# A Mamba block's scan inputs for states 9 to 11: both batches from copies scaled by ScalarE, in place of diagonals for the second batch

## The chip, the cores and the metric

One Trainium2 chip, eight cores, all running the same program on their own part of the data. No core talks to another. The metric is the device time of the slowest core in microseconds, the median of several runs. Unless said otherwise, times below are those of core 6, the slowest in the profiled execution, counted from the start of its span.

## What is computed

A decoder block on x of shape (16, 128, 256), each core with two of the sixteen batches (NB = 2): a Mamba mixer, then a WKV recurrence, then a feed-forward layer with ternary weights, each behind a layer norm and with a residual. The change lies in the scan of the mixer:

```python
def step(state, xs):
    dt_t, B_t, C_t, u_t = xs
    dA = jnp.exp(dt_t[:, :, None] * A[None])
    state = state * dA + (dt_t * u_t)[:, :, None] * B_t[:, None, :]
    y_t = jnp.einsum('bin,bn->bi', state, C_t)
    return (state, y_t)
...
y = (y + u * D) * jax.nn.silu(gate)
return y @ out_proj_w
```

There are 512 channels (i), 16 states (n) and 128 time steps. For each state n the kernel needs three things of shape channels x time: the decay exp(dt * A_n), the input dt * u * B_n, and after the scan the product with C_n, summed over n.

## The kernel before, in words

Channels lie in MT = 4 blocks of 128 partitions. A cell is one state of one block. Cells are gathered in 22 units, numbered k: units 0 to 3 are state 0, one block each; 4 to 7 are states 1 and 2 in halves; units 8 to 16 are states 3 to 11, one state each, all four blocks and both batches, 1024 columns; the tail goes by batch, with two states at once: p0 (unit 17: states 12, 13 of batch 0), l0 (unit 18: states 14, 15 of batch 0), p1 (unit 19: states 12, 13 of batch 1), and l1a and l1b (units 20 and 21: states 14, 15 of batch 1, two blocks each).

What each engine does for a unit:
- ScalarE writes the decays, one activation a cell (L631), into a ring of DECAYS = 5 buffers; for the tail into buffers of their own (tail_decay).
- The input of the scan has to be multiplied by B_n, a number for each time step. dtuT holds dt * u transposed, with time on the partitions, and b_col holds B as a column, so the product is one with a scalar for each partition. TensorE's transpose back to channels brings it in, in one of two ways (fill, L297 to L312). By diagonal: VectorE builds a 128x128 diagonal diag_b from the identity and b_col (L899 for both batches at once, L902 for one), and TensorE multiplies dtuT by it, for each block in two passes (L308). By copy: ScalarE scales all of dtuT of one batch into scan_in, 128x512 (scan_input, L572), and TensorE transposes it block by block in one pass (L311). Before the change states 1 and 2 go by diagonal for both batches, states 5 and 8 too (BOTH_BY_DIAGONAL), states 3, 4, 6, 7 and 9 to 11 by copy for batch 0 and by diagonal for batch 1, and states 12 to 15 by copy for both.
- VectorE scans the unit from PSUM (L857) into a state buffer, of which there are STATES = 6.
- GpSimd multiplies the states by C (L1044); VectorE does it for the last unit (L913).
- TensorE adds the product into PSUM, transposed (add_up, L321).

Every order is written out by hand, and each engine takes its instructions strictly in that order, so a wait holds up all that stands behind it. TensorE fills unit k, then adds up unit k - 5 (SUM_LAG); at units 12 and 15 a piece of the gate product (L334) stands between. A fill waits until the scan of the unit two before it has ended, since the fills go into a ring of two areas of PSUM. The end of its order is: fill p0, add up units 12 and 13, fill l0, add up 14 and 15, fill p1, add up 16, fill l1a and l1b, add up p0, residual(0) (L465, which waits for gate_ok), add up l0, the sums of the weights (L475), the transposes of the gated result (L330), add up p1, the output product (L456) and so on.

ScalarE's order in the loop over k is: decays of unit k, then the copies of all states up to that of unit k + 1. After unit 16 come the copies of states 12 and 13 of batch 0, eight tail decays, the copies of states 14 and 15 of batch 0, eight tail decays, the four copies of batch 1, and then a table load (L682), the gate's activation (L684), a table load (L685) and two activations of the WKV part.

The copies lie in a ring of INPUTS = 5 buffers: copy i of the list by_act waits until the fill of the unit that used copy i - 5 has ended. The diagonals lie in a ring of DIAGS = 4.

The functions that the change touches follow as they stand.

Of the kernel before, what the change touches and what calls it, by code (L numbers as in the profile page):

```python
# [40 lines left out]
SPLIT = 3  # L41
GATE_AFTER = [12, 15]
BY_BATCH = 4
SUM_LAG = 5
BOTH_BY_DIAGONAL = (5, 8)


def build_decoder(nc, x, ctxT, hid_w, gate_w, x_proj_w, dt_proj_w, out_proj_w, ffn_wT, ffn_b, vectors, out):
    NB, T, HID = x.shape
    INTER = dt_proj_w.shape[1]  # L50
    RANK = dt_proj_w.shape[0]
    NSTATE = (x_proj_w.shape[2] - RANK) // 2
# [28 lines left out]

    by_diagonal = [(n, b) for n in range(1, NSTATE - BY_BATCH) for b in range(NB) if n < SPLIT or b == 1 or n in BOTH_BY_DIAGONAL]
    by_act = [(n, 0) for n in range(SPLIT, NSTATE - BY_BATCH) if n not in BOTH_BY_DIAGONAL]
    by_act += [(n, b) for b in range(NB) for n in range(NSTATE - BY_BATCH, NSTATE)]
    DIAGS_ACT = NB
    assert DIAGS_ACT <= DIAGS
# [1011 lines left out]
```

## Time and profile before

| | us |
|---|---|
| median of 3 runs, slowest core | 84.3 (84.25 to 84.55) |
| the profiled execution's own time | 84.57 |
| its span, core 6 | 82.8 |
| spans of the eight cores | 81.6 to 82.8 |

| engine | busy us | share of the span |
|---|---|---|
| TensorE, matmuls (PE) | 75.3 | 91% |
| TensorE, weight loads (PEld) | 64.3 | 78% |
| VectorE (DVE) | 69.0 | 83% |
| ScalarE (ACT) | 61.0 | 74% |
| GpSimd (POOL) | 52.0 | 63% |

The scans of units 8 to 21 run from 31 to 63 us of the span. A busy share says how long an engine had work, not whether anything waited for that work. For that one reads the chain of waits (what was released last, step by step, back from the end) and then, engine by engine, the timeline with the idle time ahead of each instruction and what ended it. Pieces of the timeline overlap a little, as the engines are pipelined: the distance between two starts is what an instruction costs in a stream, and it is shorter than its duration. In the chain a piece starts where the one before ended.

### The profile page before, as it was taken

Reading aid. Unit: us, or ns where it says so; the run is one execution under the profiler, and the core shown is the slowest. Engines: PE = TensorE matmul, PEld = TensorE weight load, DVE = VectorE, ACT = ScalarE, POOL = GpSimd, SP = SyncE. Lnnn points to the kernel's source line nnn. Section 1 sums busy time; section 2 is a strip of 40 time slices with the busy share of each in tenths; the row PEclk is TensorE's granted clock in tenths of the full one; section 3 lists DMA queues with packets and bytes.
Section 4 is the critical chain, followed back from the end, with each engine's and each line's share of the span. In section 5 each row is a group of like instructions: output and inputs, shape, how many; then the busy total and the mean of one; then the engine's idle time right before and its main releaser. Section 6 shows DMA issues by size and latency. Waiting matters only on the chain.

```text
span 82.8 us, 1489 instructions; the slowest of 8 cores (81.6 to 82.8 us)
## 1 busy us (share of the span) xinstructions
PE 75.3 (91%) x520; PEld 64.3 (78%) x520; DVE 69.0 (83%) x117; ACT 61.0 (74%) x137; POOL 52.0 (63%) x44
## 2 busy tenths in 40 slices
PE   4979999988999789898999999999999999999750
PEld 4959854735688589797799989999989889898430
DVE  5089689788899889999999998998979552999960
ACT  2467897699999999999999999999903052363250
POOL 5405679905663999899999999899996000001500
PEclk9999999999999999999999999999999999999999
DMA  1997900000029999620000000000000000000003
GB/s 14 245 223 224 328 36 0 0 0 8 16 30 115 315 339 259 274 68 0 0 0 0 0 0 0 8 0 0 0 0 0 0 0 8 0 0 0 4 0 127
DMA packets 2631, 5.47 MB, mean 66 GB/s; under 512 B 432, under 2 KB 1344, under 8 KB 2496
## 3 DMA queue, kind: packets, MB, share of 16 engines
q1 hardware_dynamic: 2336, 4.98, 21.7%
q10 hardware_dynamic: 288, 0.39, 1.7%
q8 instruction: 4, 0.07, 0.4%
q14 instruction: 3, 0.02, 0.1%
HBM read 5.10 MB, written 0.28 MB: 65 GB/s over the span
## 4 chain that ended last, share of the span: by engine, by line
PE 69%; DVE 15%; issue 6%; DMA 4%; ACT 2%; DVEq 0%
PE psum L321 14%; PE psum L308 12%; PE psum L311 8%; DVE state L857 6%; PE psum L456 4%; PE psum L360 4%; DMA xin<-x 4%; PE psum L294 4%; PE psum L368 3%; PE psum L554 3%; PE psum L374 3%; PE psum L533 2%; PE psum L380 2%; PE psum L334 2%; DVE psum L839 2%
## 5 line engine op out<-in xcount | busy, mean ns | idle before, releaser
L1044 POOL TENSOR_TENSOR state<-state,c_rep 128x1024 f32<-128x1024 f32 (+1 forms) x17 | 34.8, 2061 | 2.2 <-DMA c_rep<-c_rows 1.4
L857 DVE TENSOR_TENSOR_SCAN state<-decay,psum 128x1024 f32<-128x1024 f32 (+1 forms) x13 | 25.3, 1949 | 1.0 <-PE psum L308 1.0
L631 ACT ACTIVATE decay<-dt,A_neg 128x254 f32<-128x254 f32 x48 | 20.2, 500 | 0.0
L308 PE MATMUL psum<-diag_b,dtuT 128*128 128x128 f32 x120 | 18.0, 279 | 0.8 <-DVE diag_b L902 0.4
L308 PEld LDWEIGHTS psum<-diag_b,dtuT 128*128 128x128 f32 x120 | 16.0, 191 | 2.2 <-DVE state L857 0.8
L321 PE MATMUL psum<-ident,state 128*128 128x128 f32 x120 | 15.6, 273 | 0.0
L321 PEld LDWEIGHTS psum<-ident,state 128*128 128x128 f32 x120 | 13.7, 141 | 1.3 <-issue 1.1
L311 PE MATMUL psum<-ident,scan_in 128*128 128x128 f32 x60 | 11.9, 274 | 0.6 <-DVE state L857 0.6
L572 ACT ACTIVATE scan_in<-dtuT,b_col 128x512 f32<-128x512 f32 x15 | 10.2, 715 | 0.0
L294 PE MATMUL psum<-ones 128*128 128x128 f32 x56 | 9.1, 322 | 1.0 <-DVE eps L750 1.0
L1052 POOL TENSOR_TENSOR x3b<-x,ffn_bias 128x256 f32<-128x256 f32 x2 | 1.5, 727 | 13.6 <-DVE x L957 13.6
L857 DVE TENSOR_TENSOR_SCAN state<-tail_decay,psum 128x1024 f32<-128x1024 f32 (+1 forms) x5 | 9.1, 1845 | 0.3 <-PE psum L311 0.3
L294 PEld LDWEIGHTS psum<-ones 128*128 128x128 f32 x56 | 8.5, 236 | 1.0 <-DVE eps L750 1.0
L311 PEld LDWEIGHTS psum<-ident,scan_in 128*128 128x128 f32 x60 | 7.6, 142 | 1.0 <-DVE state L857 1.0
L631 ACT ACTIVATE tail_decay<-dt,A_neg 128x254 f32<-128x254 f32 x16 | 6.6, 501 | 0.0
L694 ACT ACTIVATE z<-psum 128x256 f32<-128x256 f32 x4 | 1.3, 382 | 5.7 <-PE psum L330 5.7
L795 DVE SCALAR_TENSOR_TENSOR conv<-psum,vec,conv 128x254 f32<-128x254 f32 (+2 forms) x9 | 4.2, 479 | 1.0 <-ACT conv L600 0.7
L456 PE MATMUL psum<-w_out,z 128*128 128x256 f32 x16 | 4.0, 385 | 0.0
L334 PE MATMUL psum<-w_gate,xnT 128*128 128x512 f32 x8 | 3.9, 594 | 0.0
L1044 POOL TENSOR_TENSOR early<-early,c_rep 128x256 f32<-128x256 f32 x4 | 2.9, 730 | 1.4 <-DVE early L857 1.3
L1025 POOL TENSOR_SCALAR skipped<-u,vec 128x256 f32<-128x256 f32 x4 | 3.7, 947 | 0.0
L360 PE MATMUL psum<-xnT,w_hid 128*128 128x256 f32 x16 | 3.7, 384 | 0.0
(137 smaller groups left out, 119.6 us busy)
## 6 DMA issues: line engine op xcount, KB each, us to landing
c_rep<-c_rows SPq DMA_DIRECT2D x1, 1152.0 KB, 12.9
w_gate<-gate_w SPq DMA_DIRECT2D x1, 512.0 KB, 8.4
c_rep<-c_rows SPq DMA_DIRECT2D x1, 512.0 KB, 9.9
w_out<-out_proj_w SPq DMA_DIRECT2D x1, 512.0 KB, 13.7
w_x<-x_proj_w SPq DMA_DIRECT2D x1, 320.0 KB, 6.4
w_hid<-hid_w ACTq DMA_DIRECT2D x1, 256.0 KB, 4.4
w_hid<-hid_w SPq DMA_DIRECT2D x1, 256.0 KB, 4.6
w_dt<-dt_proj_w SPq DMA_DIRECT2D x1, 256.0 KB, 7.5
```

Source lines behind the costliest of these rows:

```text
L294: nc.tensor.matmul(psum[:, bank, HID:HID + P], ones[:, :], ones[:, :], start=True, stop=True)
L308: last = nc.tensor.matmul(to, dtuT[:, b, cols], diag_b[:, (made - 1) % DIAGS, :], start=True, stop=True)
L311: last = nc.tensor.transpose(to, scan_in[:, by_act.index((n, b)) % INPUTS, cols], ident[:, :])
L321: last = nc.tensor.matmul(psum[:, b, m * P:(m + 1) * P], unit_states(k)[:, i * T:(i + 1) * T], ident[:, :], start=False, stop=True, is_tra ...
L334: last = nc.tensor.matmul(psum[:, 2 + b, :], xnT[:, c, b * T:(b + 1) * T], w_gate[:, c, :], start=(c == 0), stop=(c == CT - 1))
L360: last = nc.tensor.matmul(psum[:, 2 + m, 0:TOK], w_hid[:, m, c, :], xnT[:, c, :], start=(c == 0), stop=(c == CT - 1))
L456: last = nc.tensor.matmul(psum[:, 2 + b, 0:HID], z[:, m, b * T:(b + 1) * T], w_out[:, m, :], start=False, stop=(m == MT - 1), skip_group_c ...
L572: nc.scalar.activation(scan_in[:, i % INPUTS, :], dtuT[:, b, :], ACT.Copy, scale=b_col[:, b, n:n + 1]).then_inc(in_act, 1)
L631: nc.scalar.activation(to, dt[:, m, :].rearrange("p (b t) -> p b t", b=NB)[:, :, 1:T], ACT.Exp, scale=A_neg[:, m, n:n + 1]).then_inc(decay ...
L795: nc.vector.scalar_tensor_tensor(acc[:, :, j:T], hid[:, :, 0:T - j], taps[:, tap:tap + 1], acc[:, :, j:T], ALU.mult, ALU.add).then_inc(con ...
L857: nc.vector.tensor_tensor_scan(unit_states(k), by.rearrange("p c t -> p (c t)"), source, 0.0, ALU.mult, ALU.add).then_inc(scan_ok, 1)
L1044: nc.gpsimd.tensor_tensor(s, s, cs, ALU.mult).then_inc(prod_ok, 1)
```

## The change

The list of copies, by_act, now has both batches of the states in the new constant BOTH_BY_ACT, 9, 10 and 11. The diagonals of batch 1 for these three states go. All else, the rings' sizes too, stays; the orders of the engines follow from the lists.

```diff
 BOTH_BY_DIAGONAL = (5, 8)
+BOTH_BY_ACT = (9, 10, 11)
...
-    by_diagonal = [(n, b) for n in range(1, NSTATE - BY_BATCH) for b in range(NB) if n < SPLIT or b == 1 or n in BOTH_BY_DIAGONAL]
-    by_act = [(n, 0) for n in range(SPLIT, NSTATE - BY_BATCH) if n not in BOTH_BY_DIAGONAL]
+    by_act = [(n, b) for n in range(SPLIT, NSTATE - BY_BATCH) for b in range(NB)
+              if n in BOTH_BY_ACT or (b == 0 and n not in BOTH_BY_DIAGONAL)]
+    by_diagonal = [(n, b) for n in range(1, NSTATE - BY_BATCH) for b in range(NB) if (n, b) not in by_act]
     by_act += [(n, b) for b in range(NB) for n in range(NSTATE - BY_BATCH, NSTATE)]
```

by_act starts as (3,0), (4,0), (6,0), (7,0), and goes on before with (9,0), (10,0), (11,0), (12,0), and after with (9,0), (9,1), (10,0), (10,1), (11,0), (11,1), (12,0). Counted from 0, (11,1) is copy 9 and takes the buffer of copy 4, (9,0). by_diagonal loses its last three entries.

## Rows read from the trace of the kernel before

**Rows 1.** The page: engines busy, and the chain that ended last, by engine.
```profile
PE 75.3 (91%) x520; PEld 64.3 (78%) x520; DVE 69.0 (83%) x117; ACT 61.0 (74%) x137; POOL 52.0 (63%) x44
...
PE 69%; DVE 15%; issue 6%; DMA 4%; ACT 2%; DVEq 0%
```

**Rows 2.** The chain in order of time: start us, us, what.
```profile
38.13 0.33 PE psum L311
...
42.99 0.87 PE psum L321 x8
...
43.86 0.11 PE psum L311
43.97 0.22 PE psum L308 x2
...
45.19 0.87 PE psum L321 x8
...
51.33 0.87 PE psum L311 x8
...
56.57 0.87 PE psum L311 x8
...
60.06 0.43 PE psum L465 x2
...
60.50 0.87 PE psum L321 x8
...
62.24 0.64 PE psum L330 x4
...
69.92 0.02 issue
69.95 0.39 ACT k_upd L701
```

**Rows 3.** A stretch by engine: PE, PEld, DVE, ACT, POOL busy; PEclk.
```profile
51.30:60.00 8.70, 8.70 (x82) 8.70 (x81) 8.37 (x5) 8.64 (x15) 8.42 (x5) 1.00 0.01 2
```

**Rows 4.** Timeline of ScalarE: start us, us, what, count; neighbouring ones are merged.
```profile
42.30 0.72 ACT L572 ACTIVATE scan_in<-dtuT,b_col 128x512 f32<-128x512 f32 x1
...
44.50 1.33 ACT L572 ACTIVATE scan_in<-dtuT,b_col 128x512 f32<-128x512 f32 x2
45.73 3.28 ACT L631 ACTIVATE tail_decay<-dt,A_neg 128x254 f32<-128x254 f32 x8
48.91 1.33 ACT L572 ACTIVATE scan_in<-dtuT,b_col 128x512 f32<-128x512 f32 x2
50.14 3.28 ACT L631 ACTIVATE tail_decay<-dt,A_neg 128x254 f32<-128x254 f32 x8
53.32 2.55 ACT L572 ACTIVATE scan_in<-dtuT,b_col 128x512 f32<-128x512 f32 x4
55.89 1.28 ACT L682 ACT_TABLE_LOAD   x1
57.19 1.03 ACT L684 ACTIVATE gate<-psum 128x1024 f32<-128x1024 f32 x1
```

**Rows 5.** Timeline of VectorE; in brackets the idle time before and its releaser.
```profile
42.94 0.26 DVE L902 TENSOR_SCALAR diag_b<-ident,b_col 128x128 f32<-128x128 f32 x1
43.11 2.27 DVE L857 TENSOR_TENSOR_SCAN state<-decay,psum 128x1024 f32<-128x1024 f32 x1
...
50.55 2.29 DVE L857 TENSOR_TENSOR_SCAN state<-decay,psum 128x1024 f32<-128x1024 f32 x1 [0.37 <-PE psum L308]
52.75 4.45 DVE L857 TENSOR_TENSOR_SCAN state<-tail_decay,psum 128x1024 f32<-128x1024 f32 x2
57.54 3.40 DVE L857 TENSOR_TENSOR_SCAN state<-tail_decay,psum 128x1024 f32<-128x1024 f32 x2 [0.33 <-PE psum L311]
```

**Rows 6.** Timeline of GpSimd; the second line is of a narrower window.
```profile
52.92 10.60 POOL L1044 TENSOR_TENSOR state<-state,c_rep 128x1024 f32<-128x1024 f32 x5 [0.28 <-DVE state L857]
...
59.92 3.60 POOL L1044 TENSOR_TENSOR state<-state,c_rep 128x1024 f32<-128x1024 f32 x2
```

## The prediction, made before the changed kernel was built or run

> **What bounds the kernel now.** I read the page first: TensorE is busy 91% of the span and carries 69% of the chain that ended last, VectorE 15%, ScalarE 2% [rows 1]. By these shares taking work from TensorE should pay, and giving it to ScalarE (74% busy) should be free. Shares are means, though, so I went on to the chain in order of time. Every piece from 38.13 us, where TensorE waited for a scan, to 69.92 us, where ScalarE's k_upd takes over, is TensorE's, one piece ending where the next begins [rows 2]. In that stretch the product of unit 14 (state 9) starts at 43.86 and ends at 45.19, so a unit with one batch from a diagonal costs 1.33 us: four pairs of 0.11 for a copy's transpose and 0.22 for the two passes of a diagonal's product. A unit with both batches from copies costs 0.87 (the eight pieces at 51.33, unit 17, which is p0) [rows 2].
>
> Then the other engines over the same stretch. ScalarE runs without a gap up to the table load after its last scan input [rows 4]: inputs and decays from before 42.30 until 55.89. VectorE waits for TensorE before two scans, 0.37 and 0.33 us [rows 5]. GpSimd starts unit 16's product at 52.92 after 0.28 us of idle and is then busy without a gap through unit 20, until 63.52 [rows 6]. So four engines run within a few tenths of one another, and the question is which has the slack to take what TensorE gives up. For ScalarE it can be read off. The last eight-piece fill but one, p1 (unit 19: states 12 and 13, second batch), starts at 56.57 [rows 2] and needs the second of the four inputs that start at 53.32. Four take 2.55 and one 0.72, so they start 0.61 apart: the second starts at 53.93 and ends at 54.65 [rows 4]. ScalarE is 1.92 us ahead there, and nowhere does it stand idle to catch up.
>
> **The change part by part.** *TensorE:* three units (14, 15, 16) go from 1.33 to 0.87: 3 x 0.46 = 1.38 us less, all on its chain [rows 2].
> *VectorE:* three diagonals of 128x128 go. One stands in the trace for 0.26 us, and the next scan begins 0.17 after it began (42.94, 43.11) [rows 5]; 0.5 us less in all. It can't be had in full, since unit 13's fill ends at 42.99 [rows 2] and its scan can start 0.1 later whatever VectorE does. Unit 16's scan starts some 0.9 us earlier.
> *GpSimd:* nothing is taken from it. Only its 0.28 us of idle can go [rows 6].
> *ScalarE:* three copies of 128x512 are added, at 0.61 us each in a running stream (two between 44.50 and 45.73) [rows 4]: 3 x 0.615 = 1.84 us, all ahead of the inputs and decays for the tail. This alone uses up the 1.92 us of lead.
> *The ring of five inputs* is the part that no row of before shows, since there the slots were always free. An input waits until the fill that used its slot five inputs ago has ended. With both batches in the list, state 11's second copy is input 9 and waits for input 4, state 9's first copy, which unit 14's fill reads. ScalarE reaches it at 42.30 + 3 x 0.615 = 44.14. Unit 14's fill still starts at 43.86, since nothing before it on TensorE changes, and ends at 43.86 + 0.87 = 44.73 [rows 2]. With 0.03 from a last matmul to ScalarE's start (69.92 to 69.95) [rows 2] the copy starts at 44.77: a wait of 0.63 us. Behind it in ScalarE's queue stand unit 16's decays, four inputs, sixteen tail decays and the four last inputs; all come later by 1.84 + 0.63 = 2.47. From both sides: nothing at all, if the slot is free in time, and 1.08 us, if the fill took 1.33 as before; I take 0.63, since the 0.87 is a row of the same eight transposes. The later waits of this kind (state 12 for the fill of 14, state 13 for that of 15) are met by 2 us or more before ScalarE comes.
>
> Whom does the 2.47 reach? Four consumers:
> - Fill of l0 (unit 18), reached by TensorE at 52.57: its second input, which ended at 50.24, is there at 52.71. Some 0.2 us of wait, hidden by what follows.
> - Scan of unit 18: needs all of the second eight tail decays, which ended at 50.14 + 3.28 = 53.42 [rows 4]; now 55.89. The scan began at 54.95 (52.75 and 2.20 later, by the distance from 50.55 to 52.75) [rows 5] and now begins at 55.98, 1.03 us later. It ends at 58.26, its product on GpSimd at 60.6.
> - Fill of p1: TensorE would be there at 55.2 to 55.5. The inputs end at 56.51 and 57.12 (54.65 + 2.47). One transpose goes ahead, the other seven start at 57.17; the first after a wait takes 0.33 (as at 38.13), six more 0.11 each [rows 2]: the fill ends at 58.16 instead of 57.44. **+0.72.** Behind it in TensorE's queue is all that is left: unit 16's sums, both l1 fills, the sums of the tail.
> - The gate: table load and gate activation follow the inputs, and residual(0) on TensorE waits for them. The gate ended at 57.19 + 1.03 = 58.22, now 60.69; residual(0) at 60.06 [rows 2] comes at 60.78. Hidden, by 0.05 us only.
>
> After 58.16 TensorE is again the chain: each piece follows the last, so 0.72 is carried to 69.92 and to the end. What could swallow it is a wait for another engine. The sums of unit 18, at 60.50, come to 61.22, and their product is ready at 60.6; the only other is the 0.2 us before the transposes at 62.24 (four take 0.44 otherwise), and those wait for a VectorE operation that itself waits for TensorE's sums, so it moves along [rows 2, 5]. So TensorE's 1.38 us is turned into idle time ahead of p1, and the kernel is later by 0.72. The profiled run took 84.57 us in all (span 82.8), 0.27 above the median of the runs, 84.3. On the span this is 82.8 + 0.7 = 83.5, on the profiled time 85.3, on the median **85.0 us**.
>
> The trace shows a diagonal at 0.17 to 0.26 us of VectorE against 0.61 us of ScalarE for a copy [rows 4, 5]. The Trainium skill, in "ScalarE: Activation LUTs", section "Rules for kernel authors", sends plain multiplications to VectorE and not to ScalarE, and so speaks against this change; by the rule alone, with each engine's time counted in full, ScalarE's 1.84 us for VectorE's 0.5 would make it slower by 1.3 us. The trace agrees in direction; with ScalarE's lead and the slot's wait counted, its rows give 0.72.
>
> **The rivals.** *No wait for a slot* (20%). If state 11's second copy starts at 44.14 after all, the second p1 input ends at 56.49 and the fill at 56.54 + 0.33 + 0.66 = 57.53: +0.1, **84.4 us**. For it: the margin is 0.6 us out of a sum of many steps, and any 0.3 us taken from ScalarE's stream brings the result near no change. Against it: the wait is written in the kernel, and both sides of it come from rows.
> *TensorE's gain gets through* (7%), the case on the other side. If p1's inputs were there when TensorE comes, at 55.2, it would run ahead until it meets GpSimd: unit 18's product, ready at 59.92 now, comes 0.28 earlier, at 59.64 [rows 6], and the sums start at 59.69 instead of 60.50, a gain of 0.81: **83.5 us**. It decides from 55.15 us for the second input; my sum has 57.12, and 56.49 without the slot's wait. For it speaks only that TensorE is the chain; against it the unbroken stream of ScalarE.
> *A larger delay* (10%): the gate or the late scan of unit 18 ends last. Residual(0) has 0.05 us of cover and unit 18's product 0.6, so an error of 0.5 us in ScalarE's stream goes straight into the end: **85.6 us**.
> *The clock falls* (3%). Between 42.99 and residual(0) TensorE would do nothing but transposes but for one gate product, with an idle stretch of about 1.4 us (0.6 of it behind one transpose) before p1. Its granted clock was 1.00 from 51.3 to 60.0, where all its work was transposes [rows 3], which speaks against. If the stretch from 57.17 to 62.1 ran at 1.2 instead of 2.4 GHz, its 4.9 us would double: **90 us**. The Trainium skill, in "TensorE: Matmul & The Clock Gate", section "Part 4: PE-mode transpose", says that the full clock doesn't engage for transposes, by which this case would be the rule and the stretch would cost those 4.9 us; the trace disagrees, with 1.00 over 8.7 us of them.
>
> **How the numbers follow.** The forecast has 60% (84.7 to 85.4 us), the rivals 20, 7, 10 and 3. The range from 84.2 to 85.6 leaves out the gain, the clock and half of the larger delay. Half a per cent, 0.42 us, is about what a measurement of this kernel can tell from no change. Faster by more has the third case's 0.07; within it are the first rival's 0.20 and a little of the forecast's low side, 0.22 in all; slower has 0.71.
>
> **What would show it.** ScalarE idle for about 0.6 us before a scan input at 44 to 45, released by TensorE's L311; its table load at 58.4 instead of 55.9; TensorE idle for 1 to 1.5 us before p1's fill, released by ScalarE's scan_in, and that fill near 57.2; units 14 to 16 filled in 0.87 us each; a scan of tail decays near 56.0 released by ScalarE; the granted clock at 1.00. I am wrong if ScalarE isn't what TensorE waits for at p1, or if the sums of the tail wait for GpSimd.

## The result, and the profile after

The changed kernel takes 85.43 us and the kernel before 84.28, medians of six executions each. The ratio leaves out the one execution of 87.47 us; the means of the others are 85.30 and 84.35 us. It is 1.0112, 95% interval 1.0084 to 1.0141, so the change costs 0.94 us. Forecast were 85.0 us and slower. Slow executions, nearly all with cores at a granted clock down to 0.82, are in no ratio; rows are read from cores at 0.99 to 1.00 alone, and the kernels without a ratio in the table (91.7 to 94.5 us) never had all eight cores there. All rows of this section are of core 6, the core of the rows of before, at 1.00.

One measure serves for nearly every kernel here: the stretch from the start of TensorE's first gate product (unit 12, ahead of all that changes) to the start of ScalarE's k_upd behind the tail. It leaves out the start of the kernel, where the cores differ by up to 1 us. Before, it begins here, in TensorE's timeline of core 6,

```profile
39.64 1.02 PE L334 MATMUL psum<-w_gate,xnT 128*128 128x512 f32 x2
```

and ends at 69.95 [rows 2]: 30.31 us, and 30.30 or 30.31 on all eight cores. After, it is 38.75 to 70.02 on core 6, 31.27 us, and 31.25 to 31.31 on the eight. The difference is 0.95 us. A check on it that also holds the start of the kernel is the mean span of all cores at a clock of 0.99 to 1.00, over all executions: 83.04 us against 82.09 (the kernel before, in the executions beside the first experiments), again 0.95 more.

The page of the changed kernel for core 6, busy times and the chain by engine, which answer to [rows 1]:

```profile
PE 74.9 (90%) x508; PEld 63.4 (76%) x508; DVE 67.9 (82%) x114; ACT 63.0 (76%) x140; POOL 51.9 (63%) x44
...
ACT 48%; PE 43%; issue 3%; DVE 2%; DVEq 0%
```

The busy times hardly moved: ScalarE from 61.0 to 63.0, VectorE from 69.0 to 67.9. The chain did: ScalarE's share went from 2% to 48%. Its chain in order of time (start us, us, what), against [rows 2]:

```profile
43.33 1.26 ACT scan_in L574 x2
44.60 1.59 ACT decay L633 x4
46.19 1.23 ACT scan_in L574 x2
47.42 3.19 ACT tail_decay L633 x8
50.61 1.23 ACT scan_in L574 x2
51.83 1.25 ACT tail_decay L633 x4
53.08 0.25 issue
53.33 1.69 ACT tail_decay L633 x4
55.02 1.23 ACT scan_in L574 x2
56.25 0.04 issue
56.30 0.98 PE psum L313 x7
57.28 0.87 PE psum L323 x8
58.16 0.87 PE psum L313 x8
59.03 0.87 PE psum L323 x8
59.90 0.66 PE psum L467 x2
```

Up to the second input of p1, at 56.25, every piece is ScalarE's (at the 0.25 us of "issue" its timeline has no gap); then TensorE takes over, which before had carried the chain from 38.13 us on. Two things differ from before in TensorE's part: p1's fill starts late, and residual(0) (L467) takes 0.66 us where it took 0.43. TensorE's, VectorE's and GpSimd's timelines of the same core show who waited (start us, us, engine, line, what, count, and in brackets the idle time before and its releaser):

```profile
38.75 1.02 PE L336 MATMUL psum<-w_gate,xnT 128*128 128x512 f32 x2
...
42.80 1.04 PE L313 MATMUL psum<-ident,scan_in 128*128 128x128 f32 x8
...
51.58 1.29 PE L313 MATMUL psum<-ident,scan_in 128*128 128x128 f32 x8
...
55.78 0.30 PE L313 MATMUL psum<-ident,scan_in 128*128 128x128 f32 x1 [1.16 <-ACT scan_in L574]
56.30 0.98 PE L313 MATMUL psum<-ident,scan_in 128*128 128x128 f32 x7 [0.22 <-ACT scan_in L574]
...
59.86 0.70 PE L467 MATMUL psum<-xin,ident 128*128 128x256 f32 x2
```

```profile
55.05 5.72 DVE L859 TENSOR_TENSOR_SCAN state<-tail_decay,psum 128x1024 f32<-128x1024 f32 x3 [1.87 <-ACT tail_decay L633]
```

```profile
57.42 5.91 POOL L1046 TENSOR_TENSOR state<-state,c_rep 128x1024 f32<-128x1024 f32 x3 [1.14 <-DVE state L859]
```

Between 53 and 57.5 us TensorE and VectorE now stand still for ScalarE, and GpSimd for VectorE's late scan, where before all four ran side by side. TensorE saved its 1.38 us and waits them away, and 0.73 us more, ahead of the end of p1's fill. Of these 2.11 us the timeline shows 1.16 + 0.22 as idle before p1's pieces and 0.25 as the longer fill of l0 (1.29 for 1.04); the rest lies in pieces that start behind a wait and overlap less. That the two idle times add up to just 1.38 is chance. ScalarE's own timeline, which answers to [rows 4]:

```profile
43.23 1.37 ACT L574 ACTIVATE scan_in<-dtuT,b_col 128x512 f32<-128x512 f32 x2
44.51 1.69 ACT L633 ACTIVATE decay<-dt,A_neg 128x254 f32<-128x254 f32 x4
...
54.93 2.54 ACT L574 ACTIVATE scan_in<-dtuT,b_col 128x512 f32<-128x512 f32 x4
57.49 1.28 ACT L684 ACT_TABLE_LOAD   x1
58.78 1.02 ACT L686 ACTIVATE gate<-psum 128x1024 f32<-128x1024 f32 x1
```

The two copies of state 11 take 1.37 instead of the usual 1.33: the wait for the slot is there, but 0.04 us long, not 0.63. The gate is done at 59.80, and residual(0) comes at 59.86.

The stretch can be cut at the end of p1's fill, by the pieces of the chain. Before: 57.44 - 39.64 = 17.80 us to it, 12.51 behind it. After: 57.28 - 38.75 = 18.53 and 12.74. So **0.73 us are lost at p1 and 0.23 behind it**, the 0.23 being residual(0)'s. The experiments are read by this cut.

### The profile page after: what moved, and what is told of

It is laid out like the page before. It is cut to its first block, busy times and chain, and to the rows that moved or that the text cites. A ratio compares the mean times of both kernels' runs of the same rounds, so it can differ in the third digit from the quotient of the medians.

```text
span 85.6 us, 1462 instructions; the slowest of 8 cores (83.0 to 85.6 us)
## 1 busy us (share of the span) xinstructions
PE 75.8 (89%) x508; PEld 63.8 (75%) x508; DVE 67.8 (79%) x114; ACT 62.8 (73%) x140; POOL 51.9 (61%) x44
## 4 chain that ended last, share of the span: by engine, by line
ACT 47%; PE 39%; DMA 5%; issue 4%; DVE 3%; DVEq 0%
ACT decay L633 23%; ACT scan_in L574 12%; ACT tail_decay L633 7%; PE psum L362 5%; PE psum L323 5%; DMA xin<-x 5%; PE psum L458 4%; PE psum L296 4%; PE psum L370 3%; PE psum L556 3%; PE psum L535 2%; PE psum L313 2%; ACT dt L629 2%; PE psum L525 1%; PE psum L376 1%
## 5 line engine op out<-in xcount | busy, mean ns | idle before, releaser
L310 PE MATMUL psum<-diag_b,dtuT 128*128 128x128 f32 x96 | 13.9, 281 | 0.4 <-DVE diag_b L901 0.4
L310 PEld LDWEIGHTS psum<-diag_b,dtuT 128*128 128x128 f32 x96 | 12.4, 191 | 1.6 <-DVE state L859 0.8
L574 ACT ACTIVATE scan_in<-dtuT,b_col 128x512 f32<-128x512 f32 x18 | 12.0, 710 | 0.0
L313 PEld LDWEIGHTS psum<-ident,scan_in 128*128 128x128 f32 x72 | 8.5, 141 | 3.1 <-issue 1.4
L362 PE MATMUL psum<-xnT,w_hid 128*128 128x256 f32 x16 | 4.6, 453 | 0.0
L362 PEld LDWEIGHTS psum<-xnT,w_hid 128*128 128x128 f32 x16 | 3.8, 245 | 0.6
L1009 POOL TENSOR_SCALAR upd_bias<-steps,neg_rw 128x128 f32<-128x128 f32 x2 | 1.2, 632 | 4.5 <-DVE w_min L770 4.5
```

The lines of the kernel that those rows point to most:

```text
L310: last = nc.tensor.matmul(to, dtuT[:, b, cols], diag_b[:, (made - 1) % DIAGS, :], start=True, stop=True)
L313: last = nc.tensor.transpose(to, scan_in[:, by_act.index((n, b)) % INPUTS, cols], ident[:, :])
L362: last = nc.tensor.matmul(psum[:, 2 + m, 0:TOK], w_hid[:, m, c, :], xnT[:, c, :], start=(c == 0), stop=(c == CT - 1))
L574: nc.scalar.activation(scan_in[:, i % INPUTS, :], dtuT[:, b, :], ACT.Copy, scale=b_col[:, b, n:n + 1]).then_inc(in_act, 1)
```

## The experiments

Theory: ScalarE's unbroken stream ends last at p1 and at the gate, and the ring of five buffers ties that stream to TensorE besides. Rivals: each copy costs more than its diagonal wherever it stands; the loss lies in TensorE's, VectorE's or GpSimd's part of the change; the ring alone is what costs.

### Fewer states: one, and two

```diff
-BOTH_BY_ACT = (9, 10, 11)
+BOTH_BY_ACT = (11,)
```

> The changed kernel with BOTH_BY_ACT = (11,): one added copy on ScalarE (0.61 us), one unit that TensorE fills in 0.87 instead of 1.33 us. Theory (ScalarE's unbroken stream is what ends last once its lead of 1.2 to 1.9 us over TensorE is used up): one copy stays inside the lead, TensorE's 0.46 us gets through, 83.8 us against 84.3 of before, ratio 0.995. Rival (a copy costs more than a diagonal wherever it stands, a third of the measured loss each): ratio 1.004.

```diff
-BOTH_BY_ACT = (9, 10, 11)
+BOTH_BY_ACT = (10, 11)
```

> The changed kernel with BOTH_BY_ACT = (10, 11): 1.22 us more on ScalarE, 0.92 us less on TensorE. Theory: the crossing. The second input of p1 is ready between 55.3 and 56.1 us by core, TensorE comes at 54.5 to 55.6, so that fill ends about where it did, and the gate costs residual(0) up to 0.2 us: ratio 0.998 to 1.003. Rival of a like loss for each copy: ratio 1.007.

Measured: 0.9978 of the time before for one (0.9952 to 1.0004), 1.0042 for two (1.0014 to 1.0069), beside 1.0112 for three. The stretch is 29.99 us with one, 30.64 with two, 31.26 with three. For one state the first part is 17.34 (core 0: 56.12 - 38.78): 0.46 less than before, which is TensorE's saving of one unit to the hundredth. The second part is 12.65, 0.14 more than before, as residual(0) here too stands close behind the gate (core 0 of one state, the chain):

```profile
58.74 0.58 PE psum L467 x2
```

For two states TensorE waits at p1, and fully at the gate (core 0 of two states, TensorE's timeline):

```profile
55.47 0.30 PE L313 MATMUL psum<-ident,scan_in 128*128 128x128 f32 x1 [0.39 <-ACT scan_in L574]
56.00 0.98 PE L313 MATMUL psum<-ident,scan_in 128*128 128x128 f32 x7 [0.22 <-ACT scan_in L574]
...
59.56 0.70 PE L467 MATMUL psum<-xin,ident 128*128 128x256 f32 x2
```

First part 17.91, +0.11; second 12.73, +0.22. A like loss for each copy is excluded: the first copy gains 0.32 us of stretch, the second loses 0.65 and the third 0.62. Beyond the first, each costs about what a copy takes on ScalarE (0.61 us), as if TensorE's saving did not exist. The mean spans say the same: 0.27 us less than before with one state (95% interval 0.20 to 0.34) and 0.32 more with two. So one state is a small gain, though the interval of its ratio just touches 1. The crossing came a little earlier than I had it: two states are 0.4% slower, where I expected at most 0.3%.

### ScalarE's time alone

The kernel before, with three copies that nobody reads:

```diff
                 while by_act[ahead][0] <= needed:
                     scan_input(ahead)
                     ahead += 1
+                if k in (13, 14, 15):
+                    if k > 13:
+                        act.wait_ge(spare_ok, k - 13)
+                    nc.scalar.activation(spare[:, :], dtuT[:, 1, :], ACT.Copy, scale=b_col[:, 1, k - 4:k - 3]).then_inc(spare_ok, 1)
```

> The kernel before, diagonals and all, plus three copies of 128x512 on ScalarE into a tile that nobody reads, at the places of the added copies. They wait for no fill. Theory: TensorE's 1.38 us saved is worth nothing beside ScalarE's delay, so this kernel is as slow as the changed one: p1's fill waits for ScalarE and residual(0) for the gate, ratio 1.008 to 1.011. Rival (TensorE's saving does carry part, the copies cost more than it gives): clearly slower than the changed kernel, up to 1.020. Rival (the loss is the wait for a slot of the ring): ratio near 1.000 to 1.003, as there is no such wait here.

Measured: 1.0119 (1.0070 to 1.0168); stretch 31.09 to 31.24 us. TensorE, which now comes to p1 with all its diagonals done, still waits there for ScalarE (core 0, TensorE's timeline):

```profile
55.82 0.30 PE L313 MATMUL psum<-ident,scan_in 128*128 128x128 f32 x1
56.34 0.98 PE L313 MATMUL psum<-ident,scan_in 128*128 128x128 f32 x7 [0.22 <-ACT scan_in L574]
```

VectorE still builds the diagonals, and the kernel is as slow as the changed one within the noise: 0.78 to 0.93 us of the 0.95 by the stretch. So TensorE's 1.38 us and VectorE's 0.5 us are worth nothing beside ScalarE's 1.84, and next to no part of the loss lies in transposes, buffers or VectorE. Nor is it the ring, as these copies wait for no fill.

### ScalarE's time taken back, with five buffers and with six

```diff
+                w = P // 2 if b == 1 and n in BOTH_BY_ACT else INTER
-                nc.scalar.activation(scan_in[:, i % INPUTS, :], dtuT[:, b, :], ACT.Copy,
+                nc.scalar.activation(scan_in[:, i % INPUTS, 0:w], dtuT[:, b, 0:w], ACT.Copy,
                                      scale=b_col[:, b, n:n + 1]).then_inc(in_act, 1)
```

> The changed kernel, but the three added copies write 64 of their 512 columns, so that the rest of the second batch's input of states 9 to 11 is what an earlier copy left in the buffer. TensorE, VectorE and the order of all waits are those of the changed kernel; only ScalarE's added time falls from 1.84 to about 0.75 us (two 128x128 activations on it start 0.29 us apart). Theory: the loss turns into a gain, ratio 0.992 to 0.996, limited by GpSimd's product of unit 18. Rival (the loss lies in TensorE's, VectorE's or GpSimd's part of the change, or in the ring of five): it stays near 1.011.

Measured: 1.0073 (1.0043 to 1.0103), stretch 30.88. The expected gain did not come, and the rival's 1.011 did not either. ScalarE's timeline of core 0 says why:

```profile
42.37 0.72 ACT L575 ACTIVATE scan_in<-dtuT,b_col 128x512 f32<-128x512 f32 x1
43.75 0.35 ACT L575 ACTIVATE scan_in<-dtuT,b_col 128x64 f32<-128x64 f32 x1 [0.67 <-PE psum L313]
```

The narrow copies brought ScalarE to state 11's second copy 0.67 us before unit 14's fill had ended, and it stood there, on all eight cores for 0.66 to 0.68 us. Of the 1.1 us that were taken away the ring took back more than half. My expectation had left out the ring, though the prediction had it. The next kernel has a sixth buffer, which frees that copy from unit 14 and gives it unit 12's buffer. Besides, VectorE zeroes that buffer at the start of the kernel, which will matter:

```diff
-RING, DECAYS, STATES, INPUTS, DIAGS = 2, 5, 6, 5, 4
+RING, DECAYS, STATES, INPUTS, DIAGS = 2, 5, 6, 6, 4
...
+            nc.vector.memset(scan_in[:, INPUTS - 1, :], 0.0).then_inc(consts_ok, 1)
...
-            act.wait_ge(consts_ok, 6)
+            act.wait_ge(consts_ok, 10)
```

> narrow_copies (the three added copies write 64 of 512 columns) with INPUTS = 6 buffers instead of 5, the sixth zeroed at the start. In narrow_copies ScalarE stood 0.67 us before the copy of state 11 for unit 14's fill, and p1 was late again. Theory: two limits lie one on the other, ScalarE's stream and the ring of five; with both out of the way TensorE's saving gets through: no wait before scan_in near 43.7 us, p1's fill without a wait, ratio 0.992 to 0.996. Rival (the ring is not what held narrow_copies, but decays or the tail): ratio stays near 1.007.

This kernel was measured twice, and read on cores 2 to 5 of both profiled executions.

> The same kernel as narrow_six_slots: narrow copies and six buffers. Theory: the same stretch is 29.7 us, 0.6 under before, ratio 0.993. Rival (the ring isn't the second limit): 30.9 us as in narrow_copies with five buffers, ratio 1.007.

Measured: a stretch of 29.70 to 29.78 us in the one execution and 29.68 to 29.77 in the other, 0.53 to 0.63 less than before and 1.2 less than narrow copies with five buffers. ScalarE's stream has no gap (core 2 of the second, its timeline), and TensorE waits less at p1 (its timeline):

```profile
37.96 0.95 ACT L575 ACTIVATE scan_in<-dtuT,b_col 128x512 f32<-128x512 f32 x2
...
42.85 0.95 ACT L575 ACTIVATE scan_in<-dtuT,b_col 128x512 f32<-128x512 f32 x2
43.70 1.69 ACT L634 ACTIVATE decay<-dt,A_neg 128x254 f32<-128x254 f32 x4
```

```profile
54.97 0.30 PE L313 MATMUL psum<-ident,scan_in 128*128 128x128 f32 x1
55.49 0.98 PE L313 MATMUL psum<-ident,scan_in 128*128 128x128 f32 x7 [0.22 <-ACT scan_in L575]
...
59.05 0.70 PE L467 MATMUL psum<-xin,ident 128*128 128x256 f32 x2
```

First part 56.47 - 39.50 = 16.97, 0.83 less than before; second 12.73, 0.22 more, as residual(0) still pays. The number is the expected one, but not all of it is the ring's. ScalarE begins state 9's copy 1.54 us ahead of TensorE's gate product here (37.96 and 39.50), and 1.50 to 1.56 on all eight cores read, against 1.14 to 1.16 with five buffers. Nothing before that copy waits for a slot, and six buffers without the zeroing leave the lead at 1.14 to 1.29 (the next kernel), so the 0.39 us come from the other edit, at the start of the kernel: TensorE's gate product comes 0.6 us later on the mean of the cores, ScalarE's copy only 0.2. The stretch, which begins with TensorE's gate product, counts that as a gain. The rest, 1.17 - 0.39 = 0.78 us, is what the slot had cost ScalarE. At the others' lead of 1.15 I estimate a stretch of 29.70 + 0.39 = 30.1 us, 0.2 less than before. The mean span, which holds the start, agrees: 81.94 us against 82.26 on the same chip, 0.32 less (95% interval 0.13 to 0.52). So with both limits eased a small part of TensorE's saving gets through, 0.2 to 0.3 us. What ends last at p1 is still ScalarE: its second input is there at 55.45 and TensorE at 54.97, as the narrow copies cost it some 0.7 us. The ring alone:

> The changed kernel with INPUTS = 6 and nothing else. Theory: in the changed kernel ScalarE comes to the slot only 0.04 to 0.17 us early, its stream alone is late enough, so the ratio to before stays at 1.009 to 1.011. Rival (the ring of five is what costs, as the prediction's sum had it with 0.63 us): ratio 1.004.

> The same kernel as six_slots: the change with six buffers. Theory: both limits coincide in the changed kernel, so lifting the ring alone gives back only the 0.04 to 0.17 us that ScalarE stood before the slot: stretch 31.1 to 31.25 us, ratio 1.009 to 1.011. Rival (the ring's wait is what costs, 0.6 us of it): 30.7 us, ratio 1.004.

Of its two profiled executions only the second has cores to read, 0, 1, 6 and 7: 31.09, 31.22, 31.22 and 31.20 us, against 31.25 to 31.31 with five buffers. The sixth buffer gives 0.05 us (0.2 on core 0), not 0.6. Each limit hides behind the other: the ring alone gives 0.05 us, ScalarE's time alone 0.38, and both together some 1.2 by the estimate above.

### The gate

```diff
             add_up_tail(p0)
-            residual(0)
             add_up_tail(l0)
+            residual(0)
             sum_weights()
```

> The changed kernel with residual(0), the only instruction that waits for the gate before the tail's sums are done, moved on TensorE's queue behind the sums of l0. Theory: in the changed kernel it takes 0.66 us instead of 0.43, as it comes only 0.1 us after the gate is done; 0.87 us later the weights' load is ahead again: 0.43, ratio lower by 0.23 us, 1.008 to 1.009. Rival (the 0.23 us is hidden or comes back at the sums): 1.011.

Cores 0, 1, 4 and 5 can be read: 30.98 to 30.99 us, 0.28 less than the changed kernel. The chain of core 0:

```profile
58.58 1.90 PE psum L323 x16
60.48 0.43 PE psum L467 x2
...
61.77 0.44 PE psum L332 x4
```

residual(0) is back at 0.43 us. First part 18.53, as in the changed kernel; second 12.45. Two things came that I had not listed: the transposes behind the sums take 0.44 instead of 0.64, since VectorE's operation now has more time, and the sums of p0 and l0 take 1.90 instead of 1.75, as they meet GpSimd's product of l0. Together 0.23 + 0.20 - 0.15 = 0.28. So the 0.23 us is residual(0) standing close behind the gate, and p1's 0.73 is apart from it.

### Copies by VectorE

The kernel before, with copies in place of the three diagonals, as in the change, but scaled by VectorE, in turn into a tile of their own and into the diagonals' four buffers:

```diff
+                if needed in COPY_BY_VECTOR and k < TAIL_FROM:
+                    if needed == COPY_BY_VECTOR[0]:
+                        dve.wait_ge(dtuT_ok, 2)
+                    else:
+                        dve.wait_ge(ring_ok, k - RING_FROM)
+                    nc.vector.tensor_scalar(vector_copy(needed), dtuT[:, 1, :], b_col[:, 1, needed:needed + 1], None,
+                                            ALU.mult).then_inc(copy_dve, 1)
                 scan(k)
```

> The kernel before, with the second batch of states 9 to 11 from copies of 128x512 that VectorE scales instead of diagonals of 128x128; ScalarE does what it did before. TensorE saves the same 1.38 us. VectorE pays 0.3 to 0.4 us a copy in place of 0.17 (a TENSOR_SCALAR of 128x512 takes 0.47 to 0.63 us there). Theory (the loss was ScalarE's): faster than before by 0.3 to 0.6 us, limited by GpSimd's product of unit 18, ratio 0.993 to 0.997. Rival (transposes of copies in place of diagonals give nothing, or VectorE becomes the bound before unit 16): 1.000 or more.

> The same kernel as vector_copies: second batch of states 9 to 11 from copies scaled by VectorE, ScalarE as before. Stretch from TensorE's first gate product to the start of ScalarE's k_upd, which was 30.31 us on all eight cores before and 31.26 with the change: 29.7 to 29.9 by the theory, ratio 0.993 to 0.997. Rival (the gain isn't there without ScalarE's part either): 30.3 us or more, ratio 1.000 or more.

Of the two profiled executions only the second has cores to read, 0, 1, 4 and 5: 30.25 to 30.27 us, 0.05 less than before (the mean span is 0.17 less, 95% interval 0.00 to 0.35). The loss is gone with ScalarE's part, which the theory wanted, but the gain of 0.4 to 0.6 did not come. VectorE's copy costs 0.38 us between starts (45.03 to 45.41 on core 0) in place of 0.17, three times, and the chain of core 0 runs over VectorE:

```profile
44.31 0.73 issue
45.03 0.47 DVE diag_b L921
...
50.01 0.35 issue
50.36 1.07 PE psum L322 x8
...
59.72 0.04 issue
59.75 1.09 PE psum L332 x8
```

State 10's copy is what unit 15's fill waits for, and p0's fill waits 0.35 us. What is left at p1 is 0.29 (first part 56.67 - 39.16 = 17.51). The sums of l0 then wait for GpSimd, whose products run without a gap from 35.3 us on (TensorE's weight loads, same core):

```profile
59.75 0.86 PEld L332 LDWEIGHTS psum<-ident,state 128*128 128x128 f32 x8 [0.44 <-POOL state L1062]
```

The second part is 12.76, +0.25. The rival, that VectorE becomes the bound, came nearer than the theory.

### One state and the late residual(0)

> State 11 alone by copies for both batches, as in one_state, with residual(0) behind the sums of l0. In one_state it took 0.46 to 0.58 us instead of 0.43. Theory: 0.1 to 0.2 us less than one_state, stretch 29.8 to 29.9 us, ratio 0.995 to 0.997, faster than both kernels. Rival (one copy already uses up what is to be had): as one_state, 29.99 us, ratio 0.998.

`BOTH_BY_ACT = (11,)` and the moved line together. No core of the profiled execution can be read, so there is no stretch. The other executions have 20 such cores, and their mean span is 81.67 us, 0.59 less than before on that chip (95% interval 0.38 to 0.82). So it is faster than before, by about what was expected. That it also beats one state alone, which is 0.27 under its own before on another chip, is likely but not shown.

### The table

The last column is the mean span less that of the kernel before on the same chip, in us. Its 95% intervals, got by resampling whole executions, reach about 0.1 to either side where there is a ratio, and 0.2 where there is none.

| kernel (core) | fill of p1 ends after | behind it | stretch | ratio | mean span |
|---|---|---|---|---|---|
| before (6) | 17.80 | 12.51 | 30.31 | 1 | 0 |
| change, three states (6) | 18.53 | 12.74 | 31.27 | 1.0112 | +0.95 |
| two states (0) | 17.91 | 12.73 | 30.64 | 1.0042 | +0.32 |
| one state (0) | 17.34 | 12.65 | 29.99 | 0.9978 | -0.27 |
| before + idle copies (0) | 18.48 | 12.73 | 31.21 | 1.0119 | +0.89 |
| narrow copies, 5 buffers (0) | 18.14 | 12.73 | 30.87 | 1.0073 | +0.52 |
| narrow copies, 6 buffers (2) | 16.97 | 12.73 | 29.70 | - | -0.32 |
| change, 6 buffers (6) | 18.49 | 12.73 | 31.22 | - | +0.81 |
| change, late residual(0) (0) | 18.53 | 12.45 | 30.98 | - | +0.45 |
| copies by VectorE (0) | 17.51 | 12.76 | 30.27 | - | -0.17 |
| one state, late residual(0) | | | | - | -0.59 |

## Why the prediction was right, and where it was not

**ScalarE's lead is used up, and p1's fill waits.** Shown. Forecast +0.72 us at the end of p1's fill, measured +0.73. Against TensorE's first gate product ScalarE's table load comes 57.49 - 38.75 = 18.74 us instead of 55.89 - 39.64 = 16.25: 2.49 later, with 2.47 in the sum. The scan of unit 18 comes 0.99 later (16.30 against 15.31) with 1.03 in the sum, and VectorE stands 1.87 us before it. The idle copies show that ScalarE's time alone does nearly all of it, 0.68 us of the 0.73. That the 2.49 fits the sum's 2.47 is luck, as the next point says: ScalarE's own stream, from state 9's copy to the table load, grew by only 19.90 - 17.99 = 1.91 us.

**The wait for a slot: 0.63 us in the sum, 0.04 measured on core 6.** This term was mis-sized, the idle time of 0.6 us that was to show it did not come, and the sum held by luck: another number that it took from core 6 was off by 0.58 the other way. I had taken ScalarE's position against TensorE from one core. On core 6 of before ScalarE began state 9's copy 1.74 us ahead of TensorE's gate product (37.90 against 39.64); on cores 1, 2, 3 and 7 it was 1.15. After the change core 6 has 1.16 as well; what sets this lead was not looked into. A core where ScalarE is further ahead loses the surplus at the slot (core 3, 1.42 ahead, waits 0.17 us), a core where it isn't has nothing to lose, and both come to p1 at about the same time: 31.25 to 31.31 us on all eight. No core of the changed kernel was as far ahead as 1.74, so that a surplus of 0.58 would be lost as well is argued, not shown. With a lead of 1.15 the stream alone gives +0.68: 16.75 us from that copy's start to the second input of p1 (37.90 to 54.65), 1.84 more, 1.04 for the fill, less the lead, is 18.48, which is what the idle copies show. Hence the first rival, "no wait for a slot, 84.4 us", was wrong as a mechanism: the wait was as good as absent, and the kernel was 1.1% slower. The forecast of 84.4 took the missing wait together with core 6's long lead, and no core of the changed kernel has both.

**"Hidden, by 0.05 us only", of residual(0).** This step failed: the prediction put a gate that ends just in time at no cost. The positions were right (gate done at 59.80, TensorE there at 59.90), but 0.1 us of cover is not enough: the instruction took 0.66 us for 0.43. It is the whole second part of the loss, 0.23 us, and with it the forecast's 85.0 would have been 85.2. Its mechanism was in the rival of the larger delay, as a risk of half a microsecond on top, where it was certain and small. Moving the instruction gave it back.

**TensorE's 1.38 us as idle time ahead of p1.** Shown: TensorE waits for all it saved and for 0.73 us more, 2.11 in all.

**The clock, and GpSimd.** The granted clock on core 6 stayed at 1.00, from 53 to 61 us with 1.4 us of idle and otherwise transposes and residual(0) (a stretch by engine; PEclk is the third number from the end):

```profile
53.00:61.00 8.00, 6.62 (x55) 5.92 (x54) 5.87 (x4) 7.95 (x13) 6.87 (x4) 1.00 0.01 2
```

GpSimd didn't end last in the changed kernel, where it waits 1.14 us itself. TensorE's sums of l0 did meet it in two experiments, in the kernel with VectorE's copies and with the late residual(0). The rival "TensorE's gain gets through" promised 0.81 us if p1's inputs are there in time. No experiment gives it a free way: with the narrow copies and six buffers the second input still comes 0.5 us late, and the gain is 0.2 to 0.3 us; with VectorE's copies the inputs are in time, but TensorE is held up earlier. So how much GpSimd would let through stays open.

**Which engine for the copies.** That plain multiplications belong on VectorE and not on ScalarE (the Trainium skill, "ScalarE: Activation LUTs", "Rules for kernel authors") held in direction: the same copies cost 0.61 us on ScalarE and 0.38 on VectorE, and the kernel is 1.0 us of stretch shorter with the latter. It would hardly have brought a gain either (0.05 us of stretch), since VectorE had no slack for them.

## What to carry to other kernels

Where four engines run side by side, an engine with a low share of the chain can still have no room: read its lead, the time by which its result is there early, at the instruction where the others need it (1.92 us here on core 6, 1.32 on core 1, where p1's fill starts at 55.38 and its second input ends at 54.06), and compare the added time with that, not with its busy share. Read the lead on several cores, for a lead differs from core to core where a sum of durations does not. Move work one unit at a time: one state gained 0.3 us of stretch, and each further one lost 0.6. The ring of five buffers, whose slots had always been free, became a second limit when three more copies went through it, and it stayed nearly unseen until the first limit was lifted. And a measure that begins with an engine's own instruction counts as a gain what only delays that instruction: compare with one that holds the whole kernel.

## What I had not expected of the hardware

An instruction of TensorE whose releaser comes only 0.1 us before its turn costs more than if it came earlier. residual(0), two passes of 128x256, took 0.66 us in the chain with the gate done 0.1 us before it, and 0.43 before the change, with the gate done 1.84 before it. Its weight load waited for the gate after the change, and lay beside the work ahead of it before (TensorE's weight loads on core 6, first before, then after):

```profile
59.79 0.30 PEld L465 LDWEIGHTS psum<-xin,ident 128*128 128x128 f32 x2
```

```profile
59.86 0.30 PEld L467 LDWEIGHTS psum<-xin,ident 128*128 128x128 f32 x2 [0.20 <-ACT gate L686]
```

The same instruction takes 0.58 us when the gate is done 0.17 before its turn (one state, core 0: 58.57 and 58.74) and 0.46 at 0.29 (core 4: 58.85 and 59.14). In all three cases it ends 0.75 or 0.76 us after the gate, whenever its turn was. So some 0.3 us of cover is needed for this wait to cost nothing. p1's fill shows a like cost behind a real wait: the seven transposes behind the second input take 0.98 us in the chain, where seven in a stream take 0.76 (seven eighths of 0.87).
